# The carry of the constant in seven of sixteen recurrence steps on GpSimd, and the next chunk's scale on ScalarE

**Profile.** One profiled execution on the slowest core, in us unless ns is written; L12 is line 12 of the kernel. 1 busy time (PEld: TensorE's weight loads), 2 busy tenths in 40 slices (PEclk: granted clock), 3 DMA queues, 4 the chain that ended last, 5 costly groups with the idle time before them and its releaser, 6 DMA issues.

```text
span 1633.6 us, 28343 instructions
## 1 busy us (share of the span) xinstructions
PE 1213.6 (74%) x8710; PEld 836.6 (51%) x8710; DVE 1056.7 (65%) x5286; ACT 857.8 (53%) x2534; POOL 308.7 (19%) x308
## 2 busy tenths in 40 slices
PE   7999999999899932555555565555555556999998
PEld 3665656656677721343333343333343434776776
DVE  3555556555455548988899888898889883232222
ACT  3655656656434313665666656665666655334442
POOL 3675766767401010000000000000000000000000
PEclk9999999999999955555555555555555556999999
DMA  4000000000001223000000000000000000000000
GB/s 163 2 1 2 1 1 2 1 1 2 7 1 44 60 64 115 6 9 8 7 8 7 8 9 7 9 6 9 7 8 6 9 5 1 1 8 0 7 7 7
DMA packets 33447, 25.48 MB, mean 16 GB/s; under 512 B 25608, under 2 KB 30224, under 8 KB 32528
## 3 DMA queue, kind: packets, MB, share of 16 engines
q1 hardware_dynamic: 33296, 23.67, 4.9%
HBM read 14.76 MB, written 7.41 MB: 14 GB/s over the span
## 4 chain that ended last, share of the span: by engine, by line
DVE 41%; PE 15%; issue 6%; ACT 2%; DMA 1%; SPq 0%; POOL 0%; POOLq 0%; DVEq 0%; ACTq 0%
DVE level L942 11%; DVE partial L942 7%; DVE slope L942 7%; PE bank L779 5%; PE bank L768 5%; DVE step_w L942 4%; DVE y L942 4%; PE bank L703 2%; PE bank L694 1%; ACT tau L1455 1%; DVE xw L939 1%; DVE prods L942 1%; DVE spread L939 1%; ACT slope L1462 0%; DVE turns L942 0%
## 5 line engine op out<-in xcount | busy, mean ns | idle before, releaser
L362 POOL TENSOR_SCALAR probs<-probs,row_stats 128x512 f32<-128x512 f32 (+3 forms) x256 | 273.5, 1083 | 144.1 <-DVE row_stats L955 144.0
L1447 ACT ACTIVATE w<-level,y 4x2 f32<-4x2 f32 x512 | 151.7, 296 | 210.4 <-DVE y L942 189.3
L1340 ACT ACTIVATE probs<-masked,row_stats 128x512 f32<-128x512 f32 (+3 forms) x256 | 141.6, 554 | 167.2 <-DVE row_stats L848 166.4
L1455 ACT ACTIVATE tau<-w,partial,slope 4x1 f32<-4x1 f32 x480 | 185.0, 386 | 81.0 <-DVE partial L942 39.6
L942 DVE SCALAR_TENSOR_TENSOR slope<-now,w,slope 4x270 f32<-4x270 f32 (+14 forms) x480 | 150.2, 313 | 11.3 <-ACT slope L1462 10.6
L668 PE MATMUL bank<-kg_all,mem 64*128 64x32 f32 x248 | 59.2, 400 | 123.6 <-ACT mem L1435 123.6
L942 DVE SCALAR_TENSOR_TENSOR x_rows<-bank,gate,x_rows 128x128 f32<-128x128 f32 x128 | 36.0, 344 | 168.3 <-PE bank L779 168.1
L395 POOL TENSOR_TENSOR rho<-level,neg_half 4x1 f32<-4x1 f32 x1 | 0.5, 541 | 753.0 <-DVE level L1220 753.0
L1531 ACT ACTIVATE hidden<-bank,be1T 128x512 f32<-128x512 f32 x128 | 87.1, 687 | 97.4 <-PE bank L768 94.3
L942 DVE SCALAR_TENSOR_TENSOR level<-slope,w,partial 4x36 f32<-4x36 f32 (+15 forms) x512 | 117.1, 229 | 24.4 <-DVE partial L942 2.2
L942 DVE SCALAR_TENSOR_TENSOR partial<-now,step_w,level 4x36 f32<-4x36 f32 (+15 forms) x512 | 116.8, 228 | 17.1
(11 more groups left out here) (258 smaller groups left out, 2295.2 us busy)
## 6 DMA issues: line engine op xcount, KB each, us to landing
scratch_gram<-gram SPq DMA_DIRECT2D x4, 768.0 KB, 3.8
weights<-in_W SPq DMA_DIRECT2D x2, 1024.0 KB, 12.7
weights<-in_we SPq DMA_DIRECT2D x1, 2048.0 KB, 7.8
spare<-in_we SPq DMA_DIRECT2D x1, 2048.0 KB, 12.3
now<-tab SPq DMA_DIRECT2D x32, 45.2 KB
x_rows<-in_x_rows SPq DMA_DIRECT2D x1, 1024.0 KB, 10.2
scratch_vt<-v_rows SPq DMA_DIRECT2D x4, 256.0 KB, 3.1
vv_rows<-scratch_vt SPq DMA_DIRECT2D x32, 32.0 KB, 1.8
```

The costliest lines, as they stand in the source:

```text
L362: pool.tensor_scalar(probs[:, i % SLOTS, hh, 0:W], probs[:, i % SLOTS, hh, 0:W], row_stats[:, i % 8, hh, 2:3], None, ALU.mult).then_inc(pr ...
L1340: act.activation(probs[:, i % SLOTS, hh, 0:W], masked[:, i % 2, hh, 0:W], ACT.Exp, bias=row_stats[:, i % 8, hh, 0:1], scale=-1.0, accum_ou ...
L1447: act.activation(w[:, :, t:t + 1], level[:, 2 * t + 1:2 * t + 2].unsqueeze(1).to_broadcast([B, 2, 1]), ACT.Sqrt, bias=y[:, t:t + 1], scale ...
L1455: act.activation(tau[:, t + 1:t + 2], w[:, 0, t:t + 1], ACT.Sqrt, bias=partial[:, new:new + 1], scale=slope[:, half, t, new:new + 1]).then ...
```

**Starting point.**

| what | value |
|---|---|
| median of three runs | 1639.1 us |
| the profiled execution, its own time | 1635.36 us |
| span of its trace | 1633.6 us |
| VectorE busy over the span | 1056.7 us (65%) |
| ScalarE busy over the span | 857.8 us (53%) |
| GpSimd busy over the span | 308.7 us (19%) |
| VectorE busy in 700 to 1337 us, in the recurrence | 570.33 of 637 us |
| ScalarE busy in that stretch | 395.45 us |
| GpSimd busy in that stretch | 0.00 us |
| granted TensorE clock in that stretch | 0.50 |
| VectorE's share of the chain that ended last | 41% of the span |
| ScalarE's square root `w`, mean of one | 0.296 us |

**Task.**

```python
def step(M, kv):                      # k_t: b x 64, v_t: b x 128, M: b x 64 x 128
    v_pred = einsum('bf,bfd->bd', k_t, M)
    surprise = norm(v_t - v_pred, axis=-1)
    M = M + eta_c * surprise * (k_t outer v_t)
    mu = mean(M); var = mean((M - mu) ** 2)
    return (M - mu) * rsqrt(var + EPS_LN)
M, _ = scan(step, zeros, (k, v))      # 512 steps
out = x + einsum('btf,bfd->btd', q, M) @ Wout.T
```

**Patch.** For the first seven steps of each chunk `carry_eps` leaves VectorE. GpSimd does it as two operations on 4x1 after waiting for that step's `level`, and VectorE waits for GpSimd's counter ahead of `partial`; steps 7 to 15 stay as they were. Of the scale, VectorE keeps the reciprocal in step 3. ScalarE makes its square and the diagonal right after `tau` of that step. A diagonal of the constant is made once, ahead of the recurrence.

```diff
+            for c in range(NCH):                       # GpSimd
+                half, n0 = c % 2, c * CH
+                const_now = now[0:B, half, Z_W + K_W:TAB_W].rearrange("p (u k) -> p u k", k=3)
+                pool.wait_ge(tab_in[half], landed(c))
+                for t in range(POOL_STEPS):            # POOL_STEPS = 7
+                    last, new = TAU_SQ[t % 2], TAU_SQ[(t + 1) % 2]
+                    q = 2 * (t + 2) + 1
+                    pool.wait_ge(T_made, n0 + t + 1)
+                    pool.tensor_scalar(level[:, new:new + 1], level[:, last:last + 1], const_now[:, 0, 2:3],
+                                       level[:, VAR:VAR + 1], ALU.mult, ALU.add)
+                    pool.tensor_scalar(level[:, q:q + 1], level[:, last:last + 1], const_now[:, t + 2, 1:2],
+                                       level[:, q:q + 1], ALU.mult, ALU.add).then_inc(carried, 1)
...
+            dve.tensor_scalar(start_diag[:, :], ident[0:B, 0:B], START_TAU, None, ALU.mult).then_inc(start_set, 1)
...
                     if t == RHO_STEP:                  # VectorE
-                        counted(dve.reciprocal(rho[:, 2:3], tau[:, RHO_STEP:RHO_STEP + 1]))
-                    if t == RHO_STEP + 1:
-                        counted(dve.tensor_scalar(rho[:, 0:1], rho[:, 2:3], START_TAU, None, ALU.mult))
-                        dve.tensor_scalar(rho_diag[:, :], ident[0:B, 0:B], rho[:, 2:3], START_TAU, ALU.mult,
-                                          ALU.mult).then_inc(rho_made, 1)
-                    if t == RHO_STEP + 2:
-                        counted(tt(rho[:, 1:2], rho[:, 0:1], rho[:, 0:1], ALU.mult))
+                        dve.reciprocal(rho[:, 2:3], tau[:, RHO_STEP:RHO_STEP + 1]).then_inc(rho_inverted, 1)
                     dve.wait_ge(T_made, n0 + t + 1)
-                    carry_eps(t)
+                    if t >= POOL_STEPS:
+                        carry_eps(t)
                     clamp(t + 1, level[:, 2 * t + 2:2 * t + 3])
...
+                    if t < POOL_STEPS:
+                        dve.wait_ge(carried, c * POOL_STEPS + t + 1)
                     add_square(t + 1, square_at)
                 dve.wait_ge(T_made, n0 + CH)
+                dve.wait_ge(rho_made, c + 1)
...
+                    if t == RHO_STEP:                  # ScalarE, after tau of the step
+                        act.wait_ge(rho_inverted, c + 1)
+                        if c == 0:
+                            act.wait_ge(start_set, 1)
+                        act.activation(rho[:, 1:2], rho[:, 2:3], ACT.Square, scale=START_TAU)
+                        act.activation(rho_diag[:, :], start_diag[:, :], ACT.Copy, scale=rho[:, 2:3]).then_inc(rho_made, 1)
```

More of the change, by code:

```diff
@@ L50, in seq_postln_kernel @@
     RHO_STEP = 3
+    POOL_STEPS = 7
     START_TAU = 2.0 ** -40
@@ L173, in seq_postln_kernel @@
             rho_diag = sb("rho_diag", [B, B], scope=A)
+            start_diag = sb("start_diag", [B, B], scope=A)
             rho_rep = sb("rho_rep", [F, B], scope=A)
@@ L211, in seq_postln_kernel @@
             sem, "kv_prods_done products_done spread_made lin_done lin_kept scan_chain y_made w_made T_made tau_made".split())
-        partial_made, slope_ready, rescaled, rho_made, rho_out, rho_kept, mem_scaled, pe_seen, wT_done, wT_kept = map(
-            sem, "partial_made slope_ready rescaled rho_made rho_out rho_kept mem_scaled pe_seen wT_done wT_kept".split())
+        partial_made, slope_ready, start_set, rescaled, rho_made, rho_inverted, carried, rho_out, rho_kept, mem_scaled, pe_seen, wT_done, wT_kept = map(
+            sem, "partial_made slope_ready start_set rescaled rho_made rho_inverted carried rho_out rho_kept mem_scaled pe_seen wT_done wT_kept".split())
         w_rows_made, mem_added, mem_made, mem_set, root_made, ggT_done, ggT_kept, cross_done, cross_kept, xw_made = map(
```

**After the run.** New time over old: 1.0097, so slower.

The changed kernel takes 1652.65 us (median of four runs, 1649.31 to 1655.6) against 1638.61 us before: 14.0 us slower, ratio 1.0097 with a 95% interval of 1.0077 to 1.0116. The profiled execution took 1652.82 us, its span is 1651.0 us against 1633.6.

The account below looks back on a forecast made before the run. VectorE was taken to bound the early steps, with GpSimd ending the wait after the change. Step gains and losses summed to 0 to 0.6 us a chunk, likeliest 0.3, about 10 us of 1639.1: 1629 us, range 1610 to 1655.

Parts of the forecast that it names:

- VectorE bounds the early steps, and the carry takes 0.13 us of its row of work in each: In the recurrence's early steps VectorE issues operations back to back, ScalarE's roots end in time; the carry takes 0.13 us.
- the 29 of the prediction: Without the carry, VectorE alone could start `partial` at 0.88 us; over seven steps and 32 chunks, 29 us.
- GpSimd starts 0.10 us after the operation that releases it, and VectorE 0.04 us after GpSimd: Handoffs around GpSimd's carry: it starts 0.10 us after the releasing VectorE operation; return to VectorE takes 0.04 us.
- Two operations on 4x1 take 0.54 to 0.65 us: GpSimd's two carry operations, one behind the other, were estimated at 0.54 to 0.65 us, rather the upper end.
- So a step gains 0.09 us or nothing: `partial` can start 0.92 to 1.03 us after `level`, GpSimd ending the wait; a step gains 0.09 us or nothing.
- The sum: All the early steps' gains and losses together: 0 to 0.6 us gained a chunk, likeliest 0.3, about 10 us.
- All early steps are like step 2: Step 2's timeline, with `partial` 1.01 us after `level` and a 1.3 us step, served for the early steps.
- Step 0 gains 0.13 us: Step 0 of a chunk, which waits longer for its slope, gains the carry's whole 0.13 us.
- Step 4 gains 0.15 us by the scale's move: Step 4 of a chunk gains about 0.15 us because the scale's operations leave VectorE.
- Step 3 loses 0.1 us through ScalarE's two operations: In step 3 ScalarE's two operations, 0.2 us or more each, stand ahead of `w`, losing about 0.1 us.
- On the other side, GpSimd takes 0.4 us an operation and the time is 1663 us: Slower case: `partial` starts at 1.18 us, six steps lose 0.15 us each; slower by over 0.3% had chance 0.28.

**Why the prediction was wrong.**

Forecast was 1629 us, about 10 us faster; measured was 1652.65, 14.0 us slower than 1638.61. The main cause: in the first seven steps the squared term (`partial`) now waits for GpSimd, and GpSimd's first operation is held while VectorE's update of the slopes runs, because that update reads two tensors from SBUF. It takes 0.49 us in step 1 and 0.36 us in step 6 where 0.33 us is its own length (in step 0 it is the second operation that is held). With one of the update's two tensors read from PSUM (zeros there, so the slopes stayed as they were), at the same length of the update, the hold was gone and the kernel took 1635.16 us against 1636.22 before: the hold is about 16 us (0.51 us a chunk), and without it the change would have come out even, not 10 us faster.

The Trainium skill's page "SBUF — State Buffer", section "Who interferes with whom", states that a VectorE instruction with two SBUF inputs contends with a GpSimd instruction that reads SBUF, and that one with at most one such input does not, outside the modes that take both of VectorE's port pairs (2-port modes). This case agrees on the first part: GpSimd's operation took 0.49 us beside the update of 0.45 us, and 0.33 us once one of the update's two tensors came from PSUM. On the second part it agrees where the update with one tensor input kept its length (0.35 us in step 4, GpSimd's operation 0.33 us); where that update ran in 0.33 instead of 0.45 us, GpSimd's operation still took 0.37 us, and no run shows whether such a mode was at work.

Point by point:

- *VectorE bounds the early steps, and the carry takes 0.13 us of its row of work in each.* Nearly right in steps 0 to 2, and not behind them. With GpSimd's two operations on tiles of their own, nobody waiting for them and the constant not carried in these steps, `partial` of step 1 started 0.92 instead of 1.05 us after `level`. But in step 3 the period was 1.34 us, as with the scale's move alone: `w`, behind ScalarE's two new operations, set it. In steps 4 to 6 `y` started 0.10 us after ScalarE's `tau` had ended, so ScalarE's root and no longer VectorE's row of work set it, and the periods fell by only 0.09, 0.03 and 0.03 us against the scale's move alone. The kernel took 1611.92 us against 1636.36 before and 1627.69 with the scale's move alone: the freed place was worth some 16 us, not the 29 of the prediction.
- *GpSimd starts 0.10 us after the operation that releases it, and VectorE 0.04 us after GpSimd.* Right: `level` ended at 916.87 and GpSimd started at 916.97; it ended at 917.78 and VectorE went on at 917.81.
- *Two operations on 4x1 take 0.54 to 0.65 us.* Right only where nothing holds them, and at the upper end: 0.33 us each, 0.64 us from the first start to the last end, `partial` at 1.01 to 1.02 us. At that end there is nothing to gain, since `partial` stood at 1.02 us on average over steps 1 to 6 before (1.05, 1.01, 1.04, 1.14, 1.00, 0.90). In the changed kernel they took 0.81 us in step 1, falling to 0.67 in step 6.
- *So a step gains 0.09 us or nothing.* This is the step that failed. GpSimd's time was taken from the attention stage as if it did not depend on what VectorE does meanwhile. In this stage turn_slopes always runs at that moment, and `partial` came at 1.19 us in step 1 and 1.04 in step 6. The sum had no term for this. The hold is the larger part of the error and not all of it: without it the seven steps took 9.58 us a chunk against 9.56 before, where the sum had 0.3 less.
- *All early steps are like step 2.* Also wrong, and smaller: step 6 had `partial` at 0.90 us before, so it loses 0.1 us even without the hold (period 1.17 before, 1.27 with the hold taken away).
- *Step 0 gains 0.13 us.* It gained 0.05, and not because of the hold. The second operation of GpSimd fell beside turn_slopes there and took 0.57 us; but with the hold taken away, when it ended 0.4 us before `partial`, `partial` still started at 1.46 us after `level`. What is left is VectorE's wait itself: in step 0 `partial` starts 0.31 us after the start of `step_w` in the kernels that wait there, though GpSimd is done, and 0.24 us in those that do not. These 0.07 us of the row of work stood nowhere in the sum.
- *Step 4 gains 0.15 us by the scale's move.* With the scale's move alone step 4 fell from 1.41 to 1.22 us and the kernel took 1627.69 us against 1636.36. Beside the carry's move the gain shrank to 0.03 us in step 4, since VectorE's wait for GpSimd covers it; with the carry's move alone the kernel took 1654.19 us against 1636.36, and the intervals of its ratio and of the ratio with both overlap.
- *Step 3 loses 0.1 us through ScalarE's two operations.* Mis-sized: `w` came 0.05 us later and the step lost 0.03 us with the scale's move alone.
- *On the other side, GpSimd takes 0.4 us an operation and the time is 1663 us.* The right direction and near the measured size (0.412 us on average for the first operation), though by a hold on one operation and not by the length of both.

**What to carry to other kernels.**

Before an operation goes to GpSimd, look at what VectorE runs at that moment: beside one that read two tensors from SBUF and had started first, GpSimd's operation here lasted until that one had ended and some 0.2 us more, so a length read from another stage does not hold. A place of 0.13 us in VectorE's row of work came back as 0.64 us of GpSimd between two dependent operations of every step; even undisturbed that put `partial` where VectorE alone had put it, at 1.02 us, so the slack is to be checked step by step and not in one step. And two changes in one should be timed apart: the useful half (8.7 us) could not be seen here behind the other.

**What the runs showed of the hardware that was not expected.**

- In each of the seven steps the GpSimd operation beside turn_slopes ended 0.21 to 0.23 us (median of the step) after turn_slopes ended, whether that took 0.49 or 0.31 us; with the hold taken away it was 0.05 us in step 1. VectorE's own side stayed nearly as it was: `y` took 206 ns on average instead of 201.
- turn_slopes with one tensor input took 0.33 us for 4x238 elements against 0.45 with two, but 0.35 for 4x154 against 0.36 and 0.48 for 4x270 against 0.49. The two shapes that kept their length are those in which the table operand lies in one unbroken run. Why the shapes differ was not tried.
